# Stage borders of a graph-transformer layer: last division moved into the next stage, GpSimd's drain left out, scatters from the table, degrees and weights in pieces

## What was changed

Six edits. The last pair's division (of six) leaves queries and runs in mix, on VectorE and in two pieces of columns; mix starts with the products of the first five pairs for four row tiles, and the first half of its weights is split at the end of queries. All blocks are made with `no_gpsimd_drain=True`. Edge rows are scattered straight from the table, without the copies, in other set sizes, and the last set of 14 columns stays behind the loads of the normed rows. The degree sums are made in two pieces (3 and 7 row tiles), the second inside graph. The first gate weights of the experts are split in two halves, and the last unit's down weights go to the gate's buffers, loaded, split by ScalarE and VectorE, and with hidden values of their own, instead of the down buffers and GpSimd.

```diff
@@ -37,8 +37,8 @@
 NBATCH = (E_EDGES + NG * (EPAD - 1)) // EPAD
 NBATCH += -NBATCH % 4
 ECOLS = NBATCH * EPAD // P
-SENT_FIRST = [16] * 5
-SENT = SENT_FIRST + [14] * 2 + [13] * 4
+SENT = [16] * 5 + [11] * 6 + [14]
+SENT_FIRST = 5
 ROOM = 15360
...
 TROWS = T + P
+DEGREE_TILES = [slice(0, 3), slice(3, NT)]
+DEGREE_COLS = [slice(0, 3 * TP), slice(3 * TP, AW)]
 
 
 def f32(ap):
...
-def send_edges(pool, m, first, count, at, filled, landed):
-
-    row, pair = m["set_row"][at], m["set_pair"][at]
-    if landed is not None:
-        wait_alone(pool, m["scattered"][at], landed, m["passed"])
-    pool.tensor_copy(row[:, 0:count], m["edge_row"][:, bass.ds(first, count)])
-    pool.tensor_copy(pair[:, 0:count, :], m["edge_pair"][:, bass.ds(first, count), :]).then_inc(m["set_filled"], 1)
-    wait_alone(pool, m["set_filled"], filled, m["passed"])
-    for u in range(count):
-        pool.indirect_dma_start(m["edges"], bass.IndirectOffsetOnAxis(ap=row[:, u:u + 1], axis=0),
-                                pair[:, u, :], None).then_inc(m["scattered"][at], 16)
+def send_edges(pool, m, n):
+
+    at = n % 2
+    if n >= 2:
+        wait_alone(pool, m["scattered"][at], 16 * sum(SENT[at:n:2]), m["passed"])
+    for u in range(sum(SENT[0:n]), sum(SENT[0:n + 1])):
+        pool.indirect_dma_start(m["edges"], bass.IndirectOffsetOnAxis(ap=m["edge_row"][:, u:u + 1], axis=0),
+                                m["edge_pair"][:, u, :], None).then_inc(m["scattered"][at], 16)
 
 
 def program(nc, a, out):
...
+        block = ctx.enter_context(nc.Block(no_gpsimd_drain=True))
 
         @block.sync
         def _(sp):
@@ -624,11 +621,9 @@
                       allow_small_or_imprecise_dtypes=True).then_inc(e_const, 1)
 
             pool.wait_ge(filled, 32)
-            at = [0, 0]
-            for n, count in enumerate(SENT_FIRST):
-                pool.wait_ge(rows_ready, 1 if sum(SENT_FIRST[0:n + 1]) <= EJ // 2 else 2)
-                send_edges(pool, m, sum(SENT_FIRST[0:n]), count, n % 2, n + 1, at[n % 2] or None)
-                at[n % 2] += 16 * count
+            for n in range(SENT_FIRST):
+                wait_alone(pool, rows_ready, 1 if sum(SENT[0:n + 1]) <= EJ // 2 else 2, m["passed"])
+                send_edges(pool, m, n)
 
 
...
-            own(dve.tensor_tensor(m["part"], adj3[:, 0:3, :], adj3[:, 3:6, :], ALU.add))
-            own(dve.tensor_tensor(m["part"], m["part"], adj3[:, 6:9, :], ALU.add))
-            own(dve.tensor_tensor(m["part"][:, 0, :], m["part"][:, 0, :], m["part"][:, 1, :], ALU.add))
-            own(dve.tensor_tensor(m["part"][:, 2, :], m["part"][:, 2, :], adj3[:, 9, :], ALU.add))
-            own(dve.tensor_tensor(m["column"], m["part"][:, 0, :], m["part"][:, 2, :], ALU.add))
+            for step in range(5):
+                own(fold_counts(dve, m, adj3, DEGREE_COLS[0], step))
...
                 dve.scalar_tensor_tensor(h_lo[:, :, i, :], h_rows[:, :, i, :], dis[:, i:i + 1],
                                          f32(h_hi[:, :, i, :]), ALU.mult, ALU.subtract).then_inc(h_lo_ready, 1)
+
+            a_low(0)
+            degrees(0)
+            own(fold_counts(dve, m, adj3, DEGREE_COLS[1], 0))
+            h_low(0)
+            own(fold_counts(dve, m, adj3, DEGREE_COLS[1], 1))
+            h_low(1)
+            own(fold_counts(dve, m, adj3, DEGREE_COLS[1], 2))
+            own(fold_counts(dve, m, adj3, DEGREE_COLS[1], 3))
+            fold_counts(dve, m, adj3, DEGREE_COLS[1], 4).then_inc(column_ready, 1)
+            h_low(2)
+            a_low(1)
+            degrees(1)
+            for i in range(DEGREE_TILES[1].start, NT):
+                h_low(i)
             for i in range(NT):
...
             a_high(1)
-            act.wait_ge(degree_ready, 1)
-            act.activation(dis[:], banks[6][0:TP, 0:NT], ACT.Sqrt).then_inc(sd_ready, 1)
-            act.wait_ge(dis_ready, 1)
-            for i in range(NT):
-                act.activation(h_hi[:, :, i, :], h_rows[:, :, i, :], ACT.Copy,
...
         def _(pe):
-            for i in range(NT):
-                last = pe.matmul(banks[6][0:TP, i:i + 1], column[:, i * TP:(i + 1) * TP], m["ones"][0:TP, 0:1],
-                                 start=True, stop=True)
-            last.then_inc(degree_ready, 1)
+            def degree_sums(n):
+                for i in range(DEGREE_TILES[n].start, DEGREE_TILES[n].stop):
+                    last = pe.matmul(banks[6 + n][0:TP, i:i + 1], column[:, i * TP:(i + 1) * TP],
+                                     m["ones"][0:TP, 0:1], start=True, stop=True)
+                last.then_inc(degree_ready, 1)
+
+            degree_sums(0)
             pe.wait_ge(a_lo_ready, 1)
             for s in range(NT):
+                if s == DEGREE_TILES[1].start:
...
             pool.wait_ge(setup, 6)
-            for hp in range(HP):
-                n = len(SENT_FIRST) + hp
-                if hp == HP - 1:
-                    pool.wait_ge(product, TILES)
-                    pool.wait_ge(summed, (HP - 1) * NT)
-                    for h, part in enumerate((m["xn_hi"], m["xn_lo"])):
-                        pool.dma_start(part.rearrange("p k t -> p (k t)"), m["xn"][h]).then_inc(m["xn_back"], 16)
-                send_edges(pool, m, sum(SENT[0:n]), SENT[n], n % 2, n + 1, 16 * sum(SENT[n % 2:n:2]))
+            for n in range(SENT_FIRST, len(SENT) - 1):
+                send_edges(pool, m, n)
+            pool.wait_ge(product, TILES)
+            pool.wait_ge(summed, (HP - 1) * NT)
+            for h, part in enumerate((m["xn_hi"], m["xn_lo"])):
+                pool.dma_start(part.rearrange("p k t -> p (k t)"), m["xn"][h]).then_inc(m["xn_back"], 16)
+            send_edges(pool, m, len(SENT) - 1)
 
...
+                if divides(s, D_LAG):
 
                     n = (s - D_LAG) // NT
...
+            act.wait_ge(product, SLOTS)
+            act.wait_ge(m["staged"], 32)
+            for half in WHOLE:
+                act.activation(w_hi[:, half], m["staging"][:, half], ACT.Copy).then_inc(w_hi_r, 1)
 
...
+                dve.wait_ge(w_hi_r, h + 1)
+                dve.tensor_tensor(w_lo[:, half], m["staging"][:, half], f32(w_hi[:, half]), ALU.subtract
+                                  ).then_inc(w_lo_r, 1)
 
         @block.tensor
...
+                keep("mix_lo1", [P, KB, HC], F32R, ctx)]
+        upper, lower = m["raw_d"][:, 0:T], m["ctx"][:].rearrange("p h b d -> p (h b d)")[:, 0:T]
+        divisors = m["divisors"]
+        FIRST = 4
+        ORDER = [(i, h) for h in range(2) for i in range(FIRST)] + [(i, h) for i in range(FIRST, NT) for h in range(2)]
+        PIECES = [slice(0, FIRST * TP), slice(FIRST * TP, T)]
         stats = keep("stats2", [TP, NT, 2, 6], F32, ctx)
...
+        block = ctx.enter_context(nc.Block(no_gpsimd_drain=True))
 
         @block.sync
         def _(sp):
+            chunks = HP * NT // 2
+            for v, done in enumerate(o_stored):
+                sp.wait_ge(done, 16 * len(range(v, chunks, len(o_stored))))
+            for j in range(2):
+                h = 2 * (HP - 1) + j
+                sp.dma_start(divisors[:, j, :], m["att_raw"][h, D, :].rearrange("(p c) -> p c", p=TP)).then_inc(d_in, 16)
+            for j in range(2):
+                h = 2 * (HP - 1) + j
+                sp.dma_start(upper[j * D:(j + 1) * D, :], m["att_raw"][h, 0:D, :]).then_inc(parts_in, 16)
             sp.dma_start(raw[1], a["w_pieces"][9].rearrange("p (k c) -> p k c", k=KB)).then_inc(w_loaded, 16)
+            sp.wait_ge(inverted, HP)
+            for j in range(2):
+                h = 2 * (HP - 1) + j
+                sp.dma_start(m["inverse"][h, :].rearrange("(p c) -> p c", p=TP), divisors[:, j, :]).then_inc(d_out, 16)
+            sp.wait_ge(d_out, 32 * HP)
...
+                sp.dma_start(lower[j * D:(j + 1) * D, :], m["inverse"][h:h + 1, :].broadcast_to([D, T])
+                             ).then_inc(parts_in, 16)
             sp.dma_start(gate[:].rearrange("p k e -> p (k e)"), a["gate_t"]).then_inc(gate_loaded, 16)
+            sp.dma_start(m["staging"][:], a["experts"][0, NE]).then_inc(m["staged"], 16)
+            sp.wait_ge(lo_r, 3)
+            sp.dma_start(m["raw_u"][:], a["experts"][1, NE]).then_inc(m["u_loaded"], 16)
+            sp.wait_ge(a_lo_r, 1 + HP - 1 + 2)
             sp.dma_start(m["raw_d"][:], a["experts"][2, NE]).then_inc(m["d_loaded"], 16)
-            sp.wait_ge(lo_r, 1)
...
+            pe.wait_ge(lo_r, 2)
+            for n in range(FIRST):
+                products(n, range(HP - 1))
+            pe.wait_ge(a_lo_r, 1 + HP - 1 + 1)
+            for n in range(FIRST):
+                products(n, [HP - 1])
+            for n in range(FIRST, 2 * NT):
+                i, h = ORDER[n]
+                if n == FIRST:
+                    pe.wait_ge(lo_r, 3)
+                if n == 2 * FIRST:
+                    pe.wait_ge(a_lo_r, 1 + HP - 1 + 2)
+                pe.wait_ge(added, n - 3)
+                products(n, range(HP))
+                if h and i >= L_LAG:
```

(146 more changed lines are left out.)

53 lines of the change are left out of this document (26 added, 27 removed).

## What the kernel has to compute

```python
xn = _layernorm(x)
# graph convolution
deg = segment_sum(ones, dst)                 # self loops included
norm = rsqrt(deg)[src] * rsqrt(deg)[dst]
gnn = segment_sum((xn @ W)[src] * norm[:, None], dst) + b
# attention by features, 12 heads of 64, 256 features
q, k, v = xn @ w_qkv.T
q_prime, k_prime = softmax_kernel(q, proj_mat), softmax_kernel(k, proj_mat)
d_inv = 1.0 / einsum('bhnm,bhm->bhn', q_prime, k_sum)
mix = einsum('bhnm,bhmd,bhn->bhnd', q_prime, context, d_inv) @ w_proj.T + b_proj
x = x + gnn + mix
# experts: 2 shared, 8 routed with the top 2 of each token, inner width 384
h = silu(x2 @ gate) * (x2 @ up)              # x2 = _layernorm(x)
x = x + shared.sum() / 2 + routed            # each expert: h @ down
```

## Where the time went without the edit

| what | value |
|---|---|
| time, median of 3 | 1525.9 us (1524.11 to 1531.93) |
| profiled execution, its own time | 1523.65 us |
| its span | 1521.7 us |
| TensorE (PE) busy | 1338.7 us, 88% |
| VectorE (DVE), ScalarE (ACT), GpSimd (POOL) busy | 814.0, 624.6, 558.1 us |
| TensorE idle at mix's first product | 26.9 us, released by VectorE, the low part of mix's weights |
| TensorE idle at keys' first product | 13.8 us |
| TensorE idle at the degree sums | 6.6 us, and 3.5 us after them |
| TensorE idle at experts' first product | 5.4 us |
| TensorE idle at the last unit's down product | 8.1 us, released by GpSimd, the low part of the down weights |
| GpSimd's idle time at the start of keys and of adjacency, ended by its own queue | 2.7 and 3.0 us |

### One profiled run, no edit

One profiled execution on the slowest core, in us unless ns is written; L12 is line 12 of the kernel. 1 busy time (PEld: TensorE's weight loads), 2 busy tenths in 40 slices (PEclk: granted clock), 3 DMA queues, 4 the chain that ended last, 5 costly groups with the idle time before them and its releaser, 6 DMA issues. The chain is left out here.

```text
span 1521.7 us, 24881 instructions
## 1 busy us (share of the span) xinstructions
PE 1338.7 (88%) x8828; PEld 1266.8 (83%) x8828; DVE 814.0 (53%) x1517; ACT 624.6 (41%) x1214; POOL 558.1 (37%) x389
## 2 busy tenths in 40 slices
PE   5999968996888879979882998999999999999993
PEld 5999967886666679978772897999998999999993
DVE  7790008884899962247772554332244555555541
ACT  2322217772888631037772223221034444444430
POOL 0057777785300023011211000125103666666653
PEclk9999987997899979989996899999999999999997
DMA  5442423335100040013344512012235787787853
GB/s 210 211 156 84 126 54 68 70 85 203 40 1 1 0 124 1 1 54 97 92 117 88 178 48 83 32 33 65 83 124 200 237 253 238 224 248 244 249 143 54
DMA packets 59082, 175.63 MB, mean 115 GB/s; under 512 B 27767, under 2 KB 34477, under 8 KB 49787
## 3 DMA queue, kind: packets, MB, share of 16 engines
q1 hardware_dynamic: 44443, 135.86, 26.7%
q0 software_dynamic: 14560, 38.69, 11.2%
HBM read 128.75 MB, written 45.57 MB: 115 GB/s over the span
## 5 line engine op out<-in xcount | busy, mean ns | idle before, releaser
L102 PE MATMUL bank<-room 128*128 128x256 f32 (+2 forms) x1092 | 316.1, 289 | 32.3 <-DVE mix_lo L1794 26.9
L103 PE MATMUL bank<-att_lo,room 128*128 128x256 f32 (+1 forms) x972 | 273.9, 282 | 0.0
L102 PEld LDWEIGHTS bank<-room 128*128 128x128 f32 (+1 forms) x1092 | 207.4, 190 | 33.3 <-DVE mix_lo L1794 27.4
L116 POOL DMA_INDIRECT edges<-set_pair,set_row x160 | 210.6, 1316 | 55.6 <-issue 46.5
L103 PEld LDWEIGHTS bank<-att_lo,room 128*128 128x128 f32 x972 | 184.6, 190 | 0.0
L2037 POOL TENSOR_TENSOR lo_d<-raw_d,room 128x2304 fp32r<-128x2304 f32 x19 | 110.4, 5809 | 167.9 <-ACT room L2188 167.9
L104 PE MATMUL bank<-room,lo_g 128*128 128x256 f32 (+1 forms) x486 | 137.2, 282 | 0.0
L104 PE MATMUL bank<-room,lo_u 128*128 128x256 f32 (+1 forms) x486 | 136.6, 281 | 0.0
L102 PE MATMUL bank<-room,unit_h_hi 128*128 128x384 f32 (+1 forms) x324 | 114.9, 355 | 13.6 <-POOL lo_d L2037 8.1
L103 PE MATMUL bank<-lo_d,unit_h_hi 128*128 128x384 f32 (+1 forms) x324 | 110.0, 340 | 0.0
L104 PE MATMUL bank<-room,unit_h_lo 128*128 128x384 f32 (+1 forms) x324 | 110.0, 339 | 0.0
(11 more groups left out here) (318 smaller groups left out, 3567.7 us busy)
## 6 DMA issues: line engine op xcount, KB each, us to landing
raw_d<-in_experts SPq DMA_DIRECT2D x19, 1152.0 KB, 5.1
staging<-in_experts SPq DMA_DIRECT2D x19, 1152.0 KB, 6.4
raw_u<-in_experts SPq DMA_DIRECT2D x19, 1152.0 KB, 6.5
xn<-room SPq DMA_DIRECT2D x2, 3750.0 KB, 14.9
qk<-stage SPq DMA_DIRECT2D x4, 1875.0 KB
room<-xn POOLq DMA_DIRECT2D x2, 3750.0 KB, 17.1
staging<-in_w_pieces SPq DMA_DIRECT2D x6, 1152.0 KB, 7.9
att_raw<-o_f SPq DMA_DIRECT2D x30, 128.9 KB
```

What stands on the lines that cost most here:

```text
L102: pe.matmul(out, a_hi, b_hi, start=(k == 0), stop=False)
L103: pe.matmul(out, a_hi, b_lo, start=False, stop=False)
L116: pool.indirect_dma_start(m["edges"], bass.IndirectOffsetOnAxis(ap=row[:, u:u + 1], axis=0), pair[:, u, :], None).then_inc(m["scattered"][ ...
```

## A guess before measuring

TensorE is busy for 88% of the span, so only the holes between stages and behind the last product can pay. Gains of 13 + 7.5 + 3.5 + 0 + 2 + 4.5 = 30.5 us from 1525.9 give 1495 us, range 1486 to 1506.

## On the chip

The kernel now needs 1.7% less time.

The changed kernel takes 1499.7 us (median of 4, 1497.3 to 1501.6) against 1525.0 (median of 4) for the kernel before beside it: a ratio of 0.983, with an interval of 0.981 to 0.985. The profiled execution took 1501.6 us, its span is 1499.8 against 1521.7. TensorE is busy for 1346.8 us (90% of the span), VectorE for 837.9 us against 814.0; part of the difference is old work that takes longer beside GpSimd (the ten low parts of h 16.0 us against 9.4).

What follows compares the result with a forecast made beforehand.

Steps and rivals of the forecast that it cites:

- The last division behind the first products: Queries to mix: products start near 820, last pair's first piece near 837, two holes of about 6.5 us left of 27; minus 13.
- the start of experts: Experts' start: splitting half a weight first lets TensorE begin 2 us sooner; minus 2 us.
- Norm to keys: Border before keys: without the drain (2.7) and copies between sets (about 1 us each of 5), keys begins near 219; minus 7.5 us.
- keys to adjacency: Border before adjacency: a drain of 3.0 us and copies of 2.6 go, against one more scatter of 1.5; minus 3.5 us.
- The degrees in two pieces: Graph: TensorE starts 5 to 6 us earlier, VectorE's work is not less, the first row finishes at the same time; 0.
- The end: Behind experts' products: GpSimd's subtraction and TensorE's 8.1 us wait go, four serial scatters set the end; minus 4.5 us with drain.
- The slower side: Late division, lower clock, split degrees' VectorE waits in graph, scatters colliding with keys' loads: 1534 us; chance of slower 0.02.

## Afterwards

### Why the prediction was right, and where it was wrong

The prediction said 1495 us, a gain of 30.5; the kernel takes 1499.7, a gain of 25.3. The time is in the range and the direction is right, but one of its terms had the wrong sense, and others were too small. That the number came within 5 us is in part luck: without the term of the wrong sense the gain measured is 35.4 us (1489.6 against 1525.0), 5 more than forecast, and this made up for half of the 10.1 us that the term cost.

- **Main cause of the gain.** Two of the six edits carry most of it: GpSimd's drain left out at the barriers, and the last pair's division moved behind the first products of mix. With the drains put back alone the kernel takes 1512.2 us, 12.5 more than the 1499.7 of the changed one; with the last pair's division put back alone into queries it takes 1510.4, 10.7 more. Against them stands a loss: with the degrees in one piece again it takes 1489.6, 10.1 less. The three make 13.1 us of 25.3. That the other 12.2 are what the remaining edits bring (scatters without copies, half a weight first, the last unit's down weights in the gate's buffers) is not shown: they were not run one by one, and parts needn't add up exactly.
- **The last division behind the first products: 13 us forecast, with 2 more at the start of experts.** Right. The trace has 14.7 us for both, and the run with the division back alone 10.7 in time and 12.1 in the stretch. The products start at 820.28 (820 forecast) and the last pair is ready just after 837 (837 forecast); TensorE's one hole of 26.9 us became two of 9.9 together. What the sum left out is the clock: the first products ran at 1.2 GHz (granted clock 0.50), one each 0.32 us, after 6 us of idle time, so the 60 took 13.3 us and not 10.5. It cost nothing, because the last pair was later still: the second hole shrank from 6.5 to 3.7 us by it.
- **Norm to keys 7.5 us, keys to adjacency 3.5.** Right in sum, by two misses that cancel: the last addition to the adjacency ends 10.5 us earlier, where 11 were forecast, but the first border gave 9.4 and the second 1.1. The second term doesn't follow from its own parts either: 3.0 and 2.6 less 1.5 make 4.1. What sets that border had been overlooked: GpSimd's fill of the adjacency with zeros, 10.55 us. VectorE's first operation on the edges ends with it (8.03 us, where the next takes 0.28), in the kernel before too, so the counting starts only as much earlier as GpSimd does, 10.4 us, of which 9.4 had come from the first border. This is read from the traces; no run tested it. The forecast also took the drain for a fixed 2.7 to 3.0 us. With drains back it lasted 5.85 us at keys, until 1.7 us after the last store of the projections and GpSimd's own scatters behind it had left the DMA engines; whether it waits for the store too or for the scatters alone is open. So about half of what leaving out the copies brings there depends on leaving out the drain as well: GpSimd's scatters end 6.2 us sooner in that run, keys starts 3.1 sooner.
- **The degrees in two pieces: 0 forecast.** This step failed. The forecast was that TensorE starts 5 to 6 us earlier and the first row ends at the same time, as VectorE's work is the same. TensorE's first product in graph did come 4.7 us nearer to the stage's start, but the stage took 136.1 us against 125.3, 10.8 us lost in it, 10.1 of them before the end of the first row. Two things were left out. First, the chain of the second piece (counts, sums, root, inverse, low parts) is in series with products at 1.2 GHz: TensorE's second sums could start only at 541.31, behind the third tile's product, VectorE stood idle for 3.95 us before the inverse, and TensorE's fourth tile waited until 547.64. Second, the load of the rows lands at nearly its old distance from the start of the stage (GpSimd's additions begin 26.2 us behind it, 28.0 before) while the low parts are delayed, so GpSimd's additions of the biases now fall on them. Seven low parts took 12.90 us beside GpSimd and 6.59 when GpSimd was held back, and holding it back alone brought the kernel from 1499.7 to 1495.1 us. About half of the loss is that overlap (4.6 us), the other half the chain (5.5 us, from 1495.1 to 1489.6).
- **The Trainium skill on the overlap.** "SBUF — State Buffer" (section "SBUF: two separate sides") says that VectorE and GpSimd share a pair of ports, as an exclusive lock for a whole instruction, when a VectorE operation has two SBUF inputs and GpSimd's reads SBUF. Both operations here are of that kind. The trace agrees: they take turns. While both run, each engine starts one operation every 2.50 us, VectorE at 551.88, 554.39 and 556.89, GpSimd at 553.61, 556.11 and 558.62. Alone they start 0.93 us (low parts) and 1.80 us (additions) apart, 2.73 together, so the turns overlap by some 0.2 us. For the four low parts that is 4 x (2.50 - 0.93) = 6.3 us, which is the whole difference between 12.90 and 6.59.
- **The end: 4.5 us forecast, 7.7 measured (8.6 at the last scaled rows, 0.9 given back behind them).** The mechanism was right, the term was mis-sized. The four scatters in series do set the end, TensorE's 8.1 us of waiting are gone and bring nothing by themselves: from the start of experts' products to the last scatter are 570.3 us against 572.0, a gain of 1.7, where the forecast had the second scatter some 4 us sooner. The first of the four had to wait for the scatter before it, which landed at 1474.0, so the chain did not start earlier. What was underrated is the tail: 5.9 us behind the start of the last scatter against 11.9, and 11.4 with drains back. The final drain costs 5.5 us, of which the forecast's 4.5 for chain and drain together left next to nothing.
- **The slower side.** The strongest way to a slower kernel named the split's extra waits in graph, and those came true; so did products at the lower clock in mix, but they cost nothing. 10 us of loss could not undo gains of some 35.

### What to carry to other kernels

Starting a stage's first product sooner is worth nothing if the stage's last input is no sooner: follow the chain of the second piece to its end, at the clock that the rows show behind an idle stretch, and ask which other engine's work slides onto it (moving GpSimd's additions by one wait was worth 4.6 us here). When two engines seem to slow each other, look at the operations one by one: the mean of seven low parts, 1.84 us, is of three at the old pace and four at 2.50. At a barrier, don't read GpSimd's drain as a constant: it took 2.75 us at one border before and 5.85 there once the scatters ended in the middle of a store; one that is not needed is cheap to remove. A long latency chain at the end of a stage is best put behind the products of the next stage that don't need it, here 10.7 us for one pair of six.

### What the runs showed of the hardware that was not expected

- The idle time of GpSimd that its drain makes at a barrier was 2.75 us with only scatters under way and 5.85 us with a store of 1.9 MB under way (DMA share 0.93 to 1.03 while it ran), in both cases until 1.6 to 1.7 us after GpSimd's own last packets. At the end of the program the drain cost 5.5 us, and the span went on for 6.4 us after the last packet, with the DMA engines idle.
- One and the same VectorE operation (125 x 768, two SBUF inputs and a scalar column) starts every 0.93 us alone and every 2.50 us beside GpSimd's additions of 125 x 768; these start every 1.80 us alone and every 2.50 us beside it. They take turns, one each.
- A VectorE operation on 125 columns (int16 to bf16) that takes 0.28 us elsewhere took 8.03 us beside GpSimd's fill of 10.55 us, and ended 0.06 us after it. In the kernel before it took 7.56 us and ended 0.05 us after the fill.
- Without a drain ScalarE's first instruction of keys (216.64) starts before GpSimd's last scatter of norm (216.76), and adjacency's first (363.67) while GpSimd still has two scatters to issue (364.23 and 365.72): the other engines pass the barrier before GpSimd's queued work is done.
